# One softplus activation for the step size, and three smaller moves, in a fused state-space and expert kernel

### What does this kernel compute?

```python
# x: 4 x 256 x 24 x 24, seen as 4 sequences of 2304 steps of 64 channels, one token ahead of each
seq = normalised(x)                                   # over the 256 channels
u, z = split(seq @ in_proj_w.T)                       # 128 + 128 channels
u = silu(causal_conv4(u) + conv_b)
dt, Bm, Cm = split(u @ x_proj_w.T)                    # 4, 16, 16
dt = softplus(dt @ dt_proj_w.T + dt_proj_b)           # 128 channels
h[t] = exp(dt[t] * A) * h[t-1] + dt[t] * u[t] * Bm[t] # 128 channels x 16 states
y[t] = (h[t] * Cm[t]).sum(states) + u[t] * D
x = x + (y * silu(z)) @ out_proj_w.T                  # the residual
# the first 512 tokens of image 0 then pass 8 experts:
gate = min(t @ w_gate + b, 7); up = clip(t @ w_up + b, -7, 7)
out = t + sum_e route[e] * ((up + 1) * gate * sigmoid(1.702 * gate)) @ w_down[e]
```

### Which lines change?

- `dt` is one activation of ScalarE with the softplus function, written to `DTS` in SBUF. It stands in stage 0 of the chunk before the one that uses it, between two table loads. The four passes of VectorE and the copy are gone; `DU` is made from `DTS`, at row 3 of stage 0 in place of row 2. The token ahead of the sequences is treated in the same way.
- The up half of the expert's projection stands in stage 1 on TensorE, ahead of the convolution, in place of stage 2. The second of its two limits on ScalarE stands one row later.
- The product of gate and routing weight is made on VectorE in stage 3, in place of GpSimd in stage 0 of the next chunk.
- The residual is added by TensorE, by a product of `X` with the identity in the same PSUM bank. In the loop ScalarE copies the result to `X`, in place of VectorE's addition; for the last chunk VectorE copies it.

```diff
@@ tensor
             def dt_step(k):
 ...
-                passed(pe, s_du, k)
-                passed(pe, s_dts, k)
+                passed(pe, s_dt, k)
                 nc.tensor.matmul(WD_[:, 0, :], WDT[:], U[k % 2][:], start=True, stop=True).then_inc(s_wd, 1)
 ...
                 for j in range(2):
-                    mm = nc.tensor.matmul(WZ_[:, 0, 0:TQ], WO[:, j, :], YZ[:, j::2], start=(j == 0), stop=(j == 1))
+                    nc.tensor.matmul(WZ_[:, 0, 0:TQ], WO[:, j, :], YZ[:, j::2], start=(j == 0), stop=False)
+                for b, q0, nq, at in pieces(k):
+                    mm = nc.tensor.matmul(WZ_[:, 0, at:at + nq], ID, X[:, b, q0:q0 + nq], start=False,
+                                          stop=(at + nq == TQ))
                 mm.then_inc(s_wo, 1)
 ...
-                    if s == 2 and k > K0:
-                        loop_up(k - K0 - 1)
 ...
                     if s == 0 and k < 2 * (B - 1):
                         mean_part(k)
+                    if s == 1 and k > K0:
+                        loop_up(k - K0 - 1)
                     if s == 1 and k + 2 < NCH:
                         u_step(k + 2)
@@ scalar
             def take_dt(k):
                 act.wait_ge(s_wd, k + 1)
-                passed(act, s_ss, k)
-                passed(act, s_cc, k)
-                nc.scalar.activation(RL[:], WD_[:, 0, :], ACT.Relu, bias=DTB)
-                nc.scalar.activation(EY[:], WD_[:, 0, :], ACT.Abs, bias=DTB).then_inc(s_adt, 1)
-
-            def exp_dt(k):
-                act.wait_ge(s_adt, k + 1)
-                nc.scalar.activation(EY[:], EY[:], ACT.Exp, scale=-1.0).then_inc(s_ey, 1)
-
-            def log_dt(k):
-                act.wait_ge(s_ey, k + 1)
-                passed(act, s_dt, k)
-                nc.scalar.activation(LG[:], EY[:], ACT.Ln, bias=ONE[:]).then_inc(s_lg, 1)
-                nc.scalar.activation(WD_[:, 0, :], EY[:], ACT.Identity, bias=ONE[:]).then_inc(s_w1, 1)
+                passed(act, s_odt, 16 * k)
+                passed(act, s_du, k)
+                nc.scalar.activation(DTS[:], WD_[:, 0, :], ACT.Softplus, bias=DTB).then_inc(s_dt, 1)
 ...
+
+            def limit_up_above(n):
                 act.wait_ge(s_lu1, n + 1)
                 nc.scalar.activation(WD_[:, 0, :], WD_[:, 0, :], ACT.Relu, scale=-1.0, bias=C14[:]).then_inc(s_lu2, 1)
+
+            def residual(k):
+                act.wait_ge(s_wo, k + 1)
+                for b, q0, nq, at in pieces(k):
+                    ins = nc.scalar.activation(X[:, b, q0:q0 + nq], WZ_[:, 0, at:at + nq], ACT.Copy)
+                ins.then_inc(s_x1, 1)
 ...
-                        if s == 3 and k + 2 < NCH:
-                            if r == 0:
-                                take_dt(k + 2)
-                            if r == 1:
-                                exp_dt(k + 2)
-                            if r == 2:
-                                log_dt(k + 2)
-                            if r == 3:
-                                take_c(k + 2)
+                        if k > K0 and s == 2 and r == 1:
+                            limit_up_above(k - K0 - 1)
+                        if s == 1 and r == 2 and k:
+                            residual(k - 1)
+                        if s == 0 and r == 0 and 0 < k < NCH - 1:
+                            nc.scalar.preload_act_table_set("softplus")
+                            take_dt(k + 1)
+                            nc.scalar.preload_act_table_set("natural_log_exp_and_others")
+                        if s == 3 and r == 3 and k + 2 < NCH:
+                            take_c(k + 2)
 ...
-                        if r == 2 and s == 0 and k + 1 < NCH:
-                            copy_dt(k + 1)
@@ vector
-            def log_parts(k):
-                dve.wait_ge(s_lg, k + 1)
-                dve.wait_ge(s_w1, k + 1)
-                nc.vector.scalar_tensor_tensor(LG[:], WD_[:, 0, :], 1.0, LG[:], ALU.is_gt, ALU.mult).then_inc(s_lm, 1)
-                dve.wait_ge(s_lm, k + 1)
-                nc.vector.scalar_tensor_tensor(WD_[:, 0, :], WD_[:, 0, :], 1.0, EY[:], ALU.subtract,
-                                               ALU.subtract).then_inc(s_cc, 1)
-
-            def dt_sum(k):
-                dve.wait_ge(s_cc, k + 1)
-                nc.vector.tensor_tensor(WD_[:, 0, :], RL[:], WD_[:, 0, :], ALU.subtract).then_inc(s_ss, 1)
-                dve.wait_ge(s_ss, k + 1)
-                nc.vector.tensor_tensor(WD_[:, 0, :], LG[:], WD_[:, 0, :], ALU.add).then_inc(s_dt, 1)
 ...
-                nc.vector.tensor_tensor(DU[:], U[k % 2][:], WD_[:, 0, :], ALU.mult).then_inc(s_du, 1)
+                nc.vector.tensor_tensor(DU[:], U[k % 2][:], DTS[:], ALU.mult).then_inc(s_du, 1)
 ...
-                    ins = nc.vector.tensor_tensor(X[:, b, q0:q0 + nq], X[:, b, q0:q0 + nq], WZ_[:, 0, at:at + nq], ALU.add)
+                    ins = nc.vector.tensor_copy(X[:, b, q0:q0 + nq], WZ_[:, 0, at:at + nq])
 ...
+            def weight_gate(n):
+                dve.wait_ge(s_lsg, n + 1)
+                dve.wait_ge(s_wl, 16 * (n // 2 + 1))
+                if n:
+                    dve.wait_ge(s_lin, n)
+                nc.vector.tensor_tensor(SGW[:], SGL, WR[:], ALU.mult).then_inc(s_lsw, 1)
 ...
-                        if s == 0 and r == 1 and not last:
-                            log_parts(k + 1)
-                        if s == 0 and r == 2 and not last:
-                            dt_sum(k + 1)
+                        if s == 0 and r == 3 and not last:
                             du_product(k + 1)
 ...
-                        if s == 1 and r == 2 and k:
-                            residual(k - 1)
 ...
+                        if k >= K0 and s == 3 and r == 2:
+                            weight_gate(k - K0)
@@ gpsimd
-                if s == 0 and k > K0:
-                    weight_gate(k - K0 - 1)
-            weight_gate(2 * NLOOP - 1)
```

More of the change, by code:

```diff
@@ L88, in build @@
         CROW = sb("CROW", [NS, T])
-        RL = sb("RL", [P, T])
-        EY = sb("EY", [P, T])
-        LG = sb("LG", [P, T])
         DTS = sb("DTS", [P, T])
@@ L190, in build @@
         s_tok = sem("token_steps")
-        s_lt = sem("token_log_cleaned")
         s_da = sem("decay_ready")
@@ L209, in build @@
         s_wd = sem("dt_projected")
[L210 to L216, removed]
         s_dt = sem("dt_ready")
-        s_dts = sem("dt_copied")
         s_du = sem("du_ready")
@@ L290, in spread @@
                 sp.dma_start(scr_c[k].rearrange("n q t -> q n t"), CROW[:]).then_inc(s_oc, 16)
+                sp.wait_ge(s_dt, k + 1)
+                sp.dma_start(scr_dt[k], DTS[:]).then_inc(s_odt, 16)
                 sp.wait_ge(s_du, k + 1)
                 sp.dma_start(scr_du[k], DU[:]).then_inc(s_odu, 16)
-                sp.wait_ge(s_dts, k + 1)
-                sp.dma_start(scr_dt[k], DTS[:]).then_inc(s_odt, 16)
                 sp.wait_ge(s_odu, 16 * (k + 1))
@@ L407, in token @@
                     pe.wait_ge(s_wr, 16)
-                    pe.wait_ge(s_tok, 13)
+                    pe.wait_ge(s_tok, 7)
                     nc.tensor.matmul(DA[:, 2, 8:8 + NR], REP, TM[:], start=True, stop=True).then_inc(s_tok, 1)
@@ L414, in loop_gate @@
                     pe.wait_ge(s_txn, 1)
-                    pe.wait_ge(s_du, K0 + 2)
-                    pe.wait_ge(s_dts, K0 + 2)
+                    pe.wait_ge(s_dt, K0 + 2)
                 else:
@@ L429, in loop_up @@
                     pe.wait_ge(s_lin, n)
-                pe.wait_ge(s_du, min(K0 + n + 3, NCH))
-                pe.wait_ge(s_dts, min(K0 + n + 3, NCH))
+                pe.wait_ge(s_dt, min(K0 + n + 3, NCH))
                 for i in range(2):
@@ L546, in variance_part @@
                 pe.wait_ge(s_sq, 2 * b + h + 1)
-                pe.wait_ge(s_du, k + 2)
-                pe.wait_ge(s_dts, k + 2)
+                pe.wait_ge(s_dt, k + 2)
                 for i in range(R):
@@ L560, in _ @@
             dt_step(0)
+            token(1)
             c_step(0)
-            pe.wait_ge(s_pre, 3)
             b_step(0)
             u_step(1)
-            token(1)
             token(2)
@@ L688, in token @@
                     act.wait_ge(s_tok, 3)
-                    nc.scalar.activation(TK[:, 1:2], DA[:, 2, 0:1], ACT.Abs, bias=DTB).then_inc(s_tok, 1)
-                    nc.scalar.activation(TK[:, 2:3], DA[:, 2, 0:1], ACT.Relu, bias=DTB).then_inc(s_tok, 1)
+                    nc.scalar.activation(TK[:, 1:2], DA[:, 2, 0:1], ACT.Softplus, bias=DTB).then_inc(s_tok, 1)
                     nc.scalar.activation(TK[:, 11:15], DA[:, 2, 1:1 + NQ], ACT.Copy).then_inc(s_tok, 1)
[L692 to L695, removed]
             def take_u(k):
@@ L730, in take_c @@
                 nc.scalar.activation(CROW[:], WU_[0:NS, 0, :], ACT.Copy).then_inc(s_c, 1)
[L732 to L735, removed]
             def copy_b(m):
@@ L801, in _ @@
             token(0)
-            nc.scalar.preload_act_table_set("natural_log_exp_and_others")
```

(43 more changed lines are left out.)

### What does the profiler show before the change?

How to read it: one execution, slowest core, us unless ns; L and a number is a source line. 1 busy time by engine, 2 the same in 40 slices (tenths; PEclk the granted TensorE clock), 3 DMA queues, 4 the chain that set the end, 5 groups by cost and what they waited for, 6 DMA issues and landing times.

```text
span 645.9 us, 6291 instructions
## 1 busy us (share of the span) xinstructions
PE 474.2 (73%) x1572; PEld 179.9 (28%) x1572; DVE 559.0 (87%) x629; ACT 427.3 (66%) x719; POOL 506.8 (78%) x160
## 2 busy tenths in 40 slices
PE   4646695868686668686888686878687878669596
PEld 3413141423232323131323132323232323123142
DVE  3539999999999999989897989798989997998653
ACT  3645958677686476777767786678667866784520
POOL 0027988989898679899979798979897989799900
PEclk9866778868787798798888888879787988888699
DMA  5198291928274619193828293728372937291011
GB/s 199 53 235 209 64 215 32 217 68 175 79 151 114 124 40 199 57 181 89 199 78 178 72 215 94 161 73 215 89 166 68 219 94 162 69 219 48 9 50 42
DMA packets 36492, 81.04 MB, mean 125 GB/s; under 512 B 5024, under 2 KB 6960, under 8 KB 34152
## 3 DMA queue, kind: packets, MB, share of 16 engines
q1 hardware_dynamic: 36312, 80.28, 52.1%
q10 hardware_dynamic: 144, 0.36, 0.2%
HBM read 68.22 MB, written 12.40 MB: 125 GB/s over the span
## 4 chain that ended last, share of the span: by engine, by line
DVE 34%; PE 25%; issue 20%; ACT 15%; POOL 3%; DMA 2%; SPq 1%; DVEq 0%; ACTq 0%; POOLq 0%
DVE HS L1018 19%; DVE DB L1000 6%; PE WPU L468 5%; ACT DA L749 4%; PE BQ L507 4%; PE YP L531 3%; PE YP L525 3%; PE WPD L433 3%; ACT L868 3%; ACT L862 3%; DVE WPD L986 2%; DVE LG L977 2%; DVE WPD L984 2%; POOL PR L1190 2%; DMA DTREP<-scr_dt 1%
## 5 line engine op out<-in xcount | busy, mean ns | idle before, releaser
L1190 POOL TENSOR_TENSOR PR<-HS,CREP 128x2048 f32<-128x2048 f32 x72 | 326.2, 4531 | 64.5 <-DVE HS L1018 64.5
L1018 DVE TENSOR_TENSOR_SCAN HS<-DA,CARRY,DB 128x512 f32<-128x512 f32 (+1 forms) x256 | 302.6, 1205 | 23.0 <-ACT DA L749 22.4
L749 ACT ACTIVATE DA<-DTREP,AN 128x512 f32<-128x512 f32 x288 | 196.6, 686 | 109.7 <-DVE HS L1018 104.1
L1200 POOL TENSOR_TENSOR DB<-DUREP,BS 128x1024 f32<-128x1024 f32 x72 | 170.3, 2365 | 42.1 <-DMA DUREP<-scr_du 36.9
L507 PE MATMUL BQ<-U,WB 128*128 128x512 f32 x144 | 107.9, 841 | 72.1 <-DVE DB L1000 68.6
L531 PE MATMUL YP<-PR,PB 128*32 128x512 f32 x576 | 102.6, 732 | 20.3 <-POOL PR L1190 19.8
L1000 DVE TENSOR_TENSOR DB<-DUREP,BQ 128x1024 f32<-128x1024 f32 x72 | 86.1, 1196 | 7.5 <-DMA DUREP<-scr_du 7.1
L1018 DVE TENSOR_TENSOR_SCAN HS<-DA,HINIT,DB 128x512 f32<-128x512 f32 (+1 forms) x64 | 62.9, 998 | 8.3 <-ACT DA L749 8.2
L507 PEld LDWEIGHTS BQ<-U,WB 128*128 128x128 f32 x144 | 29.5, 235 | 119.1 <-DVE DB L1000 101.5
L493 PE MATMUL WPD<-U,WDT 128*128 128x512 f32 x36 | 22.8, 718 | 36.9 <-issue 34.7
L468 PE MATMUL WPU<-XN,WU 128*128 128x256 f32 (+1 forms) x190 | 41.7, 367 | 2.6 <-DVE XN L908 2.6
(11 more groups left out here) (155 smaller groups left out, 555.9 us busy)
## 6 DMA issues: line engine op xcount, KB each, us to landing
DUREP<-scr_du SPq DMA_DIRECT2D x72, 256.0 KB, 4.5
DTREP<-scr_dt SPq DMA_DIRECT2D x72, 256.0 KB, 7.7
CREP<-scr_c SPq DMA_DIRECT2D x72, 256.0 KB, 10.5
scr_du<-DU SPq DMA_DIRECT2D x18, 256.0 KB, 2.0
scr_dt<-DTS SPq DMA_DIRECT2D x18, 256.0 KB, 2.1
GU<-in_gate_up SPq DMA_DIRECT2D x8, 512.0 KB, 9.1
X<-in_x SPq DMA_DIRECT2D x4, 576.0 KB, 6.7
DN<-in_down SPq DMA_DIRECT2D x8, 256.0 KB, 11.0
```

What stands on the lines that cost most here:

```text
L749: nc.scalar.activation(DA[:, n % RING_A, :], DTREP[k % 2][:, r, :], ACT.Exp, scale=AN[:, 4 * q + r:4 * q + r + 1]).then_inc(s_da, 1)
L1018: ins = nc.vector.tensor_tensor_scan(H[m % 2][:, r, cols], DA[:, n % RING_A, cols], DB[m % 2][:, r, cols], start[:, at:at + 1], ALU.mult, ...
L1190: nc.gpsimd.tensor_tensor(PR[m % 2][:], H[m % 2][:], CREP[k % 2][:, q, :].unsqueeze(1).to_broadcast([P, NR, T]), ALU.mult).then_inc(s_prod, 1)
L1200: nc.gpsimd.tensor_tensor(DB[m % 2][:, 2:4, :], DUREP[k % 2][:, 2:4, :], BS[m % 2][:].unsqueeze(1).to_broadcast([P, 2, T]), ALU.mult).then ...
```

### What were the times without the change?

| | |
|---|---|
| time, median of 3 (us) | 644.34 (643.84 to 647.43) |
| time of the profiled execution (us) | 648.16 |
| its span (us) | 645.9 |
| granted clock of TensorE, mean | 0.834 |
| TensorE busy (us) | 474.2 (73%) |
| VectorE busy (us) | 559.0 (87%) |
| ScalarE busy (us) | 427.3 (66%) |
| GpSimd busy (us) | 506.8 (78%) |
| DMA | 81.04 MB, 52% of 16 engines' span |

### Did it help?

Run time went down by 3.7%.

The changed kernel took 621.48 us (median of 4, 618.52 to 623.98) against 644.38 us (643.84 to 647.43): a ratio of 0.9632, 95% interval 0.9589 to 0.9674. It is 22.9 us faster; 41 us had been forecast, and the time lies just above the range.

The account below looks back on a forecast made before the run. VectorE was taken to set the pace in the loop's 18 chunks. 644.3 - 56.5 (softplus, residual) + 8.2 (routing products) - 5 (up half) + 11 (ScalarE) + 1 (TensorE) = 603 us, range 590 to 620.

Parts of the forecast that it names:

- the softplus, as forecast: VectorE, each of 18 chunks: four softplus passes of about 0.69 us taken off, about 49 us, shortening the run almost one for one.
- twelve routing products on VectorE, 8 us: Work added to VectorE: twelve products, each about the size of one softplus pass, 8 us in all.
- The allowance for ScalarE's new block, 11 us: Table loads and softplus, 3.3 us, first stage of each chunk: nearly covered by VectorE's scans; 0.7 us allowed in 16 chunks.
- The pass that combines the expert's two halves: Its 10.8 us of waiting should partly go, say 5 us, as the up half is projected one stage earlier.
- the 1 us put down for TensorE: TensorE, busy 73%, gets a short product more, for which 1 us was added.
- GpSimd comes close, but doesn't bind: GpSimd has 27.6 us of work in a chunk against some 29.5 us that a chunk should take.
- The residual and the up half: Residual off VectorE saves 7.3 us; up half one stage earlier saves say 5 us of the combining pass's wait.
- The strongest way to a slower kernel: Scans wait for ScalarE's block, the residual's copy for its product: some 60 us back, 650 us; chance of slower 0.05.

### Why the forecast had the direction right and the size wrong

The forecast was 603 us, in a range of 590 to 620; the kernel took 621.5 us, from 644.4.

**The main cause of the gain is the softplus, as forecast.** Four passes of VectorE of about 0.69 us, which stood between the scans in each of 18 chunks, are gone (49 us), and VectorE had been the engine for which ScalarE (104 us) and GpSimd (65 us) waited. With the softplus part alone the kernel took 604.9 us (ratio 0.9383, 0.9342 to 0.9425), 40 us less than before. With `u * dt` made from PSUM besides it took 595.7 us, 51 us less than the 647.0 us of the kernel before run beside it: here the time taken off VectorE came back in full. The whole change took 16.6 us more than the softplus alone.

**The step that failed first: the product of `u` and `dt` was left out of the sum as unchanged.** It kept its shape, but its second operand had moved from PSUM to SBUF. Its mean went from 686 to 1540 ns, 15.4 us in all. When it meets a running GpSimd instruction it ends about 0.55 us after that one's end, and the next GpSimd product is lengthened from 4.53 to about 5.0 us. With the softplus result kept in PSUM, that product made from there, and one ScalarE copy more, each took 0.66 us and the kernel 608.9 us: 12.6 us of the miss. The Trainium skill, page "SBUF — State Buffer", section "Who interferes with whom", states the rule: a VectorE instruction with two SBUF inputs contends with a GpSimd instruction that reads SBUF. The trace agrees, as products of the same shape with one operand in PSUM take 0.67 us beside the same GpSimd work.

**The term that was mis-sized: twelve routing products on VectorE, 8 us.** They had been priced like the softplus passes, which have one operand in PSUM. They took 16.5 us busy, for both of theirs are in SBUF: seven of the twelve met a running GpSimd instruction and ended some 0.55 us after it. And 11.2 us of waiting stood ahead of five of them, for the DMA of the next expert's routing weights: one stage earlier in a shorter chunk, the product came before its weights, whose load took some 12 us to land. With the load issued first in its chunk the wait was gone, and the kernel took 615.0 us, but each product met GpSimd and took 1960 ns. The price of the place, with `u * dt` from PSUM in both: 608.9 us on VectorE, 592.1 us on GpSimd, 16.9 us (18.5 by the ratios to the kernel before run beside each).

**The allowance for ScalarE's new block, 11 us, wasn't needed.** The scans waited 20.3 us for decays, against 30.6 before; 16 blocks of two table loads and the softplus, 3.3 us each, are covered by the three scans that VectorE has in hand: no wait for a decay stands behind one of them. All that are left but the first, 4.5 us at the start of the scans, stand behind the pair of table loads that the kernel before has too. Why these fell by 10.3 us was not measured. The pass that combines the expert's two halves had waited 10.8 us for ScalarE; 6.5 of them went, where 5 were reckoned.

**These terms close the account on VectorE.** Forecast, the profiled span of 645.9 us would have lost 41.3 us, to 604.6; it came to 616.7. `u * dt` + 15.4, routing products + 8.3, their wait + 11.2, decays - 10.3 - 11 = - 21.3, combining pass - 1.5: + 12.1 us, which is the difference. That it comes out to the tenth is chance: smaller differences cancel, among them scans 4.9 us shorter, a wait of 5.0 us in place of 0.7 ahead of the starting states, and the 1 us put down for TensorE. (The median lies 4.8 us above that span, and the median before 1.5 us below its own, which makes the rest of the some 18.5 us by which the forecast was out.)

**"GpSimd comes close, but doesn't bind" was half right.** In the changed kernel's early chunks, which have no expert, it was busy 110.7 of 113 us, and VectorE, with its waits inside `u * dt` counted as busy, 112.3. In the late ones, with the routing product taken off it, it was busy 249.8 of 278 us. With the routing product given back to it and no two-operand product on VectorE it was busy 270.0 of 270 us, and the kernel took 592.1 us, the fastest of those run. GpSimd's 6.9 us in each quarter, 27.6 us in a chunk, is the floor that the softplus brought within reach; the late chunks have the routing product's 1.26 us on top, the trace's GpSimd instructions overlap by some 0.07 us each, and from one `u * dt` to the next it was then 28.3 us on average.

**The residual and the up half matter little.** With `u * dt` from PSUM and the routing product on GpSimd the kernel took 592.1 us with both moves and 595.7 us with neither (ratios 0.9145, 0.9117 to 0.9174, and 0.9206, 0.9182 to 0.9230): 3.6 us, where 7.3 and 5 had been put in the sum. With GpSimd busy 270.0 of 270 us VectorE no longer paces the late chunks, which is the likely reason. Which of the two brings the 3.6 us wasn't measured.

The strongest way to a slower kernel, in which the scans wait for all of ScalarE's new block and the residual's copy waits for its product, didn't come about: no scan waited for the block, and ScalarE idled 0.0 us ahead of the copies.

### What carries over to other kernels?

When a change moves an operand from PSUM to SBUF, price again the instructions that read it, even those it doesn't name: in this loop, where GpSimd is nearly always busy, a VectorE product with two SBUF operands took up to 2.65 us in place of 0.66, the rest of a GpSimd instruction and 0.55 us, and held up the next by 0.45 us. Before work is taken off a second engine, look which of the two will have room once the main part of the change is in: here GpSimd could carry the routing product at 270 of 270 us, while VectorE paid 16.9 us for it. And an instruction that moves to an earlier place takes its DMA's deadline with it.

### What did the runs show of the hardware that was not expected?

A VectorE instruction that waits for GpSimd in this way doesn't always get the next turn. With the routing product on GpSimd and the two-operand `u * dt`, one such product took 9.30 us, through the end of one GpSimd drive and three more instructions (1.28, 4.51 and 2.35 us) that followed without a gap, and ended 0.55 us after the last; others took up to 2.6 us. The four runs of that kernel took 605.0 to 618.1 us, while the same kernel with `u * dt` from PSUM stayed within 590.6 to 593.1 us. That the long waits make the spread is likely from this one trace, not shown. And they don't come every time: the kernel with the softplus part alone, which has the same two products in the same places, stayed within 603.5 to 607.1 us, and its longest `u * dt` took 2.62 us. The Trainium skill, "SBUF — State Buffer", section "🔬 SBUF: two separate sides", says that whichever of the two starts first has the pair for its whole instruction and the other fully blocks. The trace agrees on the blocking. The order it shows is another: that `u * dt` began at 313.04 us by the trace, and three GpSimd instructions that began at 313.76 us and later went ahead of it.
